# One packed word for four expert numbers, read by the queue that loads expert weights

**Profiler page.** One profiled execution on the slowest core, in us unless ns is written; L12 is line 12 of the kernel. 1 busy time (PEld: TensorE's weight loads), 2 busy tenths in 40 slices (PEclk: granted clock), 3 DMA queues, 4 the chain that ended last, 5 costly groups with the idle time before them and its releaser, 6 DMA issues. The chain is left out here.

```text
span 2137.4 us, 31886 instructions
## 1 busy us (share of the span) xinstructions
PE 1805.6 (84%) x10221; PEld 1438.6 (67%) x10221; DVE 1328.3 (62%) x3769; ACT 825.7 (39%) x2696; POOL 1012.9 (47%) x913
## 2 busy tenths in 40 slices
PE   3567868899889996984766899999999989997997
PEld 2443657788778785883655677776777768874765
DVE  7888858799988886872346444445322356664354
ACT  8430665788866664611322211112222221112121
POOL 0666688788877776015556133332333335540000
PEclk8578677776689998956997999999999999998999
DMA  9999942522279998805765222222233223321000
GB/s 320 363 364 361 310 56 3 123 3 2 2 214 346 352 344 261 285 3 172 207 176 95 102 89 91 100 93 71 91 94 103 87 72 114 123 78 51 16 15 23
DMA packets 233747, 308.66 MB, mean 144 GB/s; under 512 B 88349, under 2 KB 162753, under 8 KB 233594
## 3 DMA queue, kind: packets, MB, share of 16 engines
q1 hardware_dynamic: 123306, 262.03, 35.6%
q0 software_dynamic: 65504, 14.80, 8.7%
q10 hardware_dynamic: 44784, 29.93, 4.7%
HBM read 179.35 MB, written 127.33 MB: 143 GB/s over the span
## 5 line engine op out<-in xcount | busy, mean ns | idle before, releaser
L522 POOL DMA_INDIRECT adj<-edgeF x391 | 606.6, 1551 | 240.4 <-issue 109.5
L2039 PE MATMUL bank<-hparts,count_ring 128*128 128x512 f32 x1875 | 535.8, 423 | 5.9 <-issue 3.6
L568 POOL CAST count_ring<-xT 128x640 fp32r<-128x640 f16 x375 | 277.9, 741 | 472.4 <-PE bank L2039 435.7
L2039 PEld LDWEIGHTS bank<-hparts,count_ring 128*128 128x128 f32 x1875 | 343.9, 190 | 92.6 <-issue 16.2
L1791 PE MATMUL bank<-rows,xT 128*128 128x256 f32 x1250 | 278.0, 383 | 35.6 <-DVE xT L1168 35.5
L1791 PEld LDWEIGHTS bank<-rows,xT 128*128 128x128 f32 x1250 | 237.9, 192 | 75.4 <-DVE xT L1168 38.7
L1681 PE MATMUL key_banks<-ident,edgeF 128*128 128x128 f32 x832 | 166.2, 383 | 113.1 <-DVE accF L1001 58.4
L1681 PEld LDWEIGHTS key_banks<-ident,edgeF 128*128 128x128 f32 x832 | 157.0, 289 | 127.4 <-DVE accF L1001 69.3
L1001 DVE SCALAR_TENSOR_TENSOR accF<-key_banks,edgeF,oh 128x128 bf16<-128x128 f32 (+6 forms) x272 | 157.0, 638 | 28.6 <-ACT accF L714 18.7
L700 ACT ACTIVATE gF<-key_banks,edgeF 128x1024 bf16<-128x1024 f32 x96 | 101.6, 1109 | 76.3 <-PE bank L1701 74.3
L781 ACT ACTIVATE accF<-hT 128x128 f16<-128x128 f32 x325 | 98.2, 308 | 70.9 <-DMA hT<-adj 70.9
(11 more groups left out here) (445 smaller groups left out, 3146.3 us busy)
## 6 DMA issues: line engine op xcount, KB each, us to landing
adj<-hT SPq DMA_DIRECT2D x25, 3200.0 KB
xT<-adj_c SPq DMA_DIRECT2D x75, 800.0 KB
hT<-adj SPq DMA_DIRECT2D x26, 1600.0 KB
vals<-adj SPq DMA_DIRECT2D x24, 1600.0 KB
adj_c<-accF ACTq DMA_DIRECT2D x125, 160.0 KB
xs_d<-oh SPq DMA_DIRECT2D x14, 512.0 KB
xT<-in_L_ffn_W SPq DMA_DIRECT2D x112, 64.0 KB
accF<-xs_d ACTq DMA_DIRECT2D x56, 128.0 KB
```

The lines of the kernel that those rows point to most:

```text
L522: pool.indirect_dma_start(adj, bass.IndirectOffsetOnAxis(ap=idx[:, u:u + 1], axis=0), sums[:, u, :], None, compute_op=ALU.add).then_inc(se ...
L568: nc.gpsimd.tensor_copy(count_ring[:, a:b], counts[:, k % 2, a:b]).then_inc(sem("chunks"), 1)
L2039: last = mm(o, count_ring[:, d * P:(d + 1) * P], hparts[:, d, :], start=d == 0, stop=d == T - 1)
```

**Starting point.**

| what | value |
|---|---|
| median of three runs | 2131.13 us |
| the profiled execution's own time | 2139.16 us |
| its span on the core, from the first to the last instruction | 2137.4 us |
| TensorE busy, share of the span | 84% |
| VectorE, ScalarE, GpSimd busy | 62%, 39%, 47% |
| tile loop, from the first load behind the first four tiles to the last | 1007.4 to 1109.6 us of the span |

**Reference program.**

```python
xf = x.reshape(-1, D)                       # 3125 x 256, normalised
logits = xf @ router_w.T + router_b         # 32 experts
idx = jnp.argmax(logits, axis=-1)
h = relu(einsum('nd,ndh->nh', xf, W1[idx]) + b1[idx])      # H = 64
out = relu(einsum('nh,nhd->nd', h, W2[idx]) + b2[idx])
```

**Modification.** VectorE packs the numbers of four tiles into one word, as e0 + 32 e1 + 1024 e2 + 32768 e3, in fp32 on one partition: one copy and three pairs of a multiply and an add, 14 words in all, each operation waiting for the one before. It then casts 14 words where it cast 56 numbers. SyncE reads one word for four tiles with one checked load at a fixed address, and takes each number out with a shift and a mask in registers. The hardware loop of six passes is gone: tiles 4 to 55 are written out, with constants in the waits and in the buffer numbers. The waits and the two loads of a tile are the same. The other engines' programs are untouched.

```diff
-            def expert_of(n):
-                return sp.value_load(eidx[32:33, bass.ds(n, 1)], min_val=0, max_val=EX - 1)
+            def four_experts(q):
+                word = sp.value_load(eidx[32:33, q:q + 1], min_val=0, max_val=EX ** 4 - 1)
+                return [(word >> (5 * s)) & (EX - 1) for s in range(4)]
...
-            for s in range(4):
-                load_tile(expert_of(s), s)
+            for s, e in enumerate(four_experts(0)):
+                load_tile(e, s)
...
-            with sp.Fori(0, FT // 8 - 1) as it:
-                e = expert_of(it * 8 + 4)
-                for s in range(4, 12):
-                    following = expert_of(it * 8 + (s + 1)) if s < 11 else None
-                    sp.wait_ge(sem("f_h_done"), it * 8 + (s - 1))
-                    load_tile(e, s % 8)
-                    e = following
-            for n in range(FT - 4, FT):
-                e = expert_of(n)
-                sp.wait_ge(sem("f_h_done"), n - 1)
-                load_tile(e, n % 8)
+            for q in range(1, FT // 4):
+                for s, e in enumerate(four_experts(q)):
+                    sp.wait_ge(sem("f_h_done"), 4 * q + s - 1)
+                    load_tile(e, (4 * q + s) % 8)
...
-            V.tensor_copy(eidx[32:33, 0:FT], f_exp[32:33, :]).then_inc(sem("routed"), 1)
+            packed = top[32:33, FT:FT + FT // 4]
+            four = f_exp[32:33, :].rearrange("p (q s) -> p q s", s=4)
+            link(V.tensor_copy(packed, four[:, :, 3]))
+            for s in (2, 1, 0):
+                link(V.tensor_scalar(packed, packed, float(EX), None, ALU.mult))
+                link(V.tensor_tensor(packed, packed, four[:, :, s], ALU.add))
+            V.tensor_copy(eidx[32:33, 0:FT // 4], packed).then_inc(sem("routed"), 1)
```

**Estimate beforehand.** The prediction took SP's own instructions to bound the tile loop. It counted 45 x (2.02 - 1.55) = 21.2 us won, less 1.5 us of packing, 19.7 us off 2131.13: 2111.4 us, with a range from 2101 to 2125.

**After the run.** The edit saved 0.79% of the run time.

The changed kernel took 2112.65 us (median of four runs, 2111.78 to 2114.49), against 2130.80 us (2127.73 to 2133.83) for the kernel before in the same comparison. The medians differ by 18.2 us. The ratio of the comparison is 0.9921, with a 95% interval from 0.9909 to 0.9933; it isn't the quotient of the two medians, and gives 16.8 us, between 14 and 19. Forecast were 2111.4 us, and 19.7 us of gain.

A forecast was written before the change was run, and what follows sets the result against it.

The forecast's parts named there:

- What bounds the kernel before: Tile loop: SP's own instructions set the pace at 2.02 us a tile, not the buffers or a computing engine.
- SP's own step after the change: SP's tile loop: 5.74 us for a group of four, 1.44 us a tile, 1.50 us with stalls.
- What is late next: Tile loop after the change: a step of 1.55 us, between SP's 1.50 and the buffers' 1.62.
- The gain of 21.2 us on 45 steps: Steps from tile 4 to tile 49 alone: 45 x (2.02 - 1.55) = 21.2 us won.
- The packing: VectorE ahead of TABLE: seven added operations of 0.22 us delay the stage's start, costing 1.5 us; lower bound nothing.
- The register load: SP's checked load: priced by the trace's 266 ns row, not the skill page's floor of about 600 ns.
- TensorE as the bound: Rival, tile loop: TensorE sets 1.32 us a tile, 30.0 us won, 2101.1 us; chance 0.08.
- Transfers as the bound: Rival, tile loop: at a lasting 225 GB/s a tile takes 1.79 us, 8.9 us won, 2122.2 us; chance 0.15.
- A check of each number, or two: Rivals, SP's unpacking: one check per number gives 2120.9 us, chance 0.13; two give 2132.6, no change, chance 0.08.
- Slower by stalls of written-out code: Rival, SP's tile loop: a 0.70 us first-run stall in every tile, 9.6 us slower, 2140.7 us; chance 0.08.

The follow-up runs named there:

- experiment 10: The kernel before, checked loads and loop kept, with eight W1 buffers and tiles 4 to 7 loaded ahead of the loop: 2122.26 us, ratio 0.9970.
- experiment 2: The kernel before with its tile loop written out, one checked load per tile kept, no packing: 2119.77 us, ratio 0.9966.
- experiment 3: The changed kernel with the hardware loop kept, two packed words a pass and one added semaphore increment per tile: 2115.80 us, ratio 0.9945 to the kernel before.
- experiment 1: The kernel before, unchanged, run again for a second profile: 2130.44 us.
- Experiment 7: The changed kernel with all words of tiles 4 to 55 read into registers ahead of the stage: 2107.91 us, ratio 0.9907 to the kernel before.
- experiment 9: The changed kernel, unchanged, run again for a second profile: 2110.38 us, ratio 0.9910 to the kernel before.
- experiment 4: The changed kernel with the packing done six times, 35 more VectorE operations ahead of the cast: 2111.64 us, ratio 0.9932 to the kernel before.
- experiment 8: The changed kernel with eight W1 buffers, biases asked for before the table is ready, and all words read ahead: 2100.18 us, ratio 0.9866 to the kernel before.

**Why the prediction was right, point by point.**

**What bounds the kernel before: right.** Twice as many buffers left SP's step near 2.0 us (experiment 10), while less work per tile on SP shortened it each time, in experiments 2 and 3 and in the change.

**SP's own step after the change: right, and by its parts.** A group of four was put at 5.74 us; the undisturbed one shown above takes 5.79. It has the seven register operations that were counted, at 33 to 45 ns each. With the stalls 1.50 us a tile were foretold, and 1.50 is what remains without the waits for buffers (69.71 - 2.2 us over 45 tiles).

**What is late next: right in size, less so in its reason.** 1.55 us was taken as lying between SP's 1.50 and a buffers' turn of 1.62; 1.549 came out. But a landing of 5.78 us, the worst place of the earlier trace rows, didn't become the rule: issue to use rose from 3.7 us (experiment 1) to 4.7. The turn also has a part that the prediction left out, 0.32 us from the end of the product to the next issue. So four buffers allowed one tile in (4.7 + 0.71 + 0.32) / 4 = 1.43 us, below SP's step. SP stayed the bound, and the buffers added 0.05 us, in seven tiles of 45. That a value between the two bounds met 1.549 so closely is in part luck. Experiment 7 shows how near the buffers were all the same.

**The gain of 21.2 us on 45 steps: some 2 us too large.** At SP's loads it is 45 x (2.008 - 1.549) = 20.7 us. At TensorE it is less, since the weights of tile 49 land later in a loop that runs faster: from issue to use it takes 4.5 us where it took 3.2 in experiment 1. By the updates of the weights' semaphores in the traces, both its loads have landed 4.3 us after the first is issued, and 3.1 in experiment 1. The first products of tiles 0 and 49 in experiment 1:

```profile
1000.28 0.31 PE L1825 MATMUL bank<-accF,xT 96*128 96x128 bf16 x1
...
1095.25 0.23 PE L1825 MATMUL bank<-accF,xT 96*128 96x128 bf16 x1 [0.30 <-DMA xT<-in_L_ffn_W]
```

and in the changed kernel:

```profile
998.43 0.27 PE L1825 MATMUL bank<-accF,xT 96*128 96x128 bf16 x1
...
1074.16 0.22 PE L1825 MATMUL bank<-accF,xT 96*128 96x128 bf16 x1
```

That is 95.0 us in experiment 1 against 75.7 in the changed kernel, and 76.2 in experiment 9, so 19 us. The step that was mis-sized is the count of the gain at the loads' issue: the end of the stage hangs on the landing. From there on the tail is fixed, as foretold: from tile 49's first product to POOL's first gather pass 15.3 us in experiment 1 and 14.9 in the changed kernel.

**The packing: too dear.** Its time on VectorE was right (1.41 us against 1.5). Its price seems to be about half of that, some 0.8 us, since experiment 4 shows half of a longer delay going into the wait for the biases; for the short one this is an estimate. The prediction had named that wait as the reason for its lower bound. With 19 us from the loop and 0.8 of packing, some 18 us follow; 18.2 were measured by the medians, 16.8 by the ratio. The two errors stood against each other.

**The register load.** The page of the Trainium skill that the prediction named ("DMA: Bandwidth & Descriptors", section "Latency and other measured facts") has some 600 ns as a floor for it; the loads of the changed kernel last 263 to 647 ns, 293 in the middle. The row was the better guide here.

**The rivals.** *TensorE as the bound* wasn't reached by the change, but by experiment 8; the reason given against it, that the DMA engines would need a share of 1.06, fell there. *Transfers as the bound* at 225 GB/s: the changed kernel moves 266. The 138 GB/s that the same page of the Trainium skill, section "Bandwidth", has for transfers of 64 KB issued from GpSimd aren't a limit of this loop either. *A check of each number, or two:* no such instruction in SP's lines. *Slower by stalls of written-out code:* experiment 2 and the changed kernel have the written-out program and no stall in every tile. The 0.70 us of the earlier trace rows were not seen there as a rule; single instructions are longer (a register load of 0.65 us, a DMA issue of 1.61 us).

**What stays open.** From the end of VectorE's last result of the stage to the end of the span, the twelve profiles have between 1021.2 and 1023.8 us, without order. So a microsecond can't be traced from two profiles, and what the packing costs isn't settled to better than that: a few tenths of a microsecond and the full 1.4 are both within reach. What makes single SP instructions long was not tried.

**What to carry to other kernels.**

An engine that only issues has no busy share in the profile, and can still be the bound: divide the time between two of its loads by the number of steps, add up its instructions by line, and see whether it waits for anything. Work taken off such an engine counts in full until the next limit, which may lie close by; here removing SP's last checked loads alone gave next to nothing, doubling the buffers alone left SP's step at 1.50 us, and both together (with the biases early besides) took the stage to TensorE's pace. Count such a gain where the data is used, not where it is asked for: here landings got longer when the loop got faster.

**What the runs showed of the hardware that was not expected.**

A DMA share near 1 was no wall. The prediction took 1.40 us a tile (0.70 of 2.0 us) as all that the DMA engines could do; in experiment 8 they moved the same 0.40 MB in 1.32 us, at a recorded share of 1.03 and 302 GB/s. Why the recorded share can pass 1 was not tried. Here it went with longer landings rather than with a limit: by the semaphores' updates, as far as the traces have them, the two loads of a tile between tiles 10 and 48 took 3.2 us on average in experiment 1 (share 0.71), 4.4 in the changed kernel (0.90) and 4.8 in experiment 8 (1.02).

A load that is asked for later can land sooner after it is asked for. In experiment 4 the biases were asked for 8.3 us later, measured from the same VectorE operation, and VectorE could go on only 4.2 us later.
